# Centring and scaling the attended rows of a second graph layer with VectorE's three-operand instruction

### Which function is being tuned?

```
# layer 0: attention with four edge types, layer norm, feed-forward (GELU), layer norm -> features
q, k, v = heads(features @ Wq), heads(features @ Wk), heads(features @ Wv)   # 8 heads of 32
e = einsum('whqd,whkd->whqk', q, k)
e = where(e >= 0, e, 0.2 * e)
attn = softmax(where(adj > 0, e, NEG))
h = einsum('whqk,whkd->whqd', attn, v)            # back to rows of 256
out = layernorm(h, g1, b1)                        # (h - mean) * rsqrt(var + eps) * g1 + b1
out = concatenate([out, features]) @ Wffn.T
return layernorm(out, g2, b2) + features
```

### Which lines change?

The same arithmetic, (o1 - mean) * factor, is written as another instruction. Before, mean and factor were both scalars, one per partition. After, the mean remains a scalar, and the factor becomes a second tensor operand of 256 elements per partition, made by reading the one number repeatedly (a broadcast of the column). Waits, semaphores and the place in VectorE's order stay.

```
                     for g in range(G):
-                        V_.tensor_scalar(o1[:, g], o1[:, g], mv[:, g, 0:1], mv[:, g, 1:2], ALU.subtract,
-                                         ALU.mult).then_inc(S["o1_normed"], 1)
+                        V_.scalar_tensor_tensor(o1[:, g], o1[:, g], mv[:, g, 0:1], mv[:, g, 1:2].broadcast_to([P, D]),
+                                                ALU.subtract, ALU.mult).then_inc(S["o1_normed"], 1)
```

### What did one profiled run look like?

The page is one execution under the profiler, slowest core; times in us unless marked ns, Lnnn a source line. Parts: engine busy times, 40 slices in busy tenths (PEclk is TensorE's granted clock), DMA queues, the critical chain, the costliest instruction groups (busy, mean ns, idle before and its releaser), DMA issues.

```text
span 2362.9 us, 82437 instructions
## 1 busy us (share of the span) xinstructions
PE 2257.5 (96%) x30016; PEld 1832.1 (78%) x30016; DVE 2062.3 (87%) x5580; ACT 2133.4 (90%) x6027; POOL 2006.5 (85%) x2133
## 2 busy tenths in 40 slices
PE   4799999999999999999999999999999999999973
PEld 2578888877878878888888887888888888788762
DVE  5679999999999999999999998999999999899963
ACT  4699999999999999999999999999999999999962
POOL 5678888888988988988888888888888888888863
PEclk8899999999999999999999999999999999999996
DMA  6447767676676776767767777677676676776643
GB/s 169 81 83 124 124 120 125 117 128 121 121 126 119 123 129 115 124 124 120 121 121 129 120 122 128 114 124 131 112 126 125 118 122 122 127 123 120 113 82 63
DMA packets 950390, 280.97 MB, mean 119 GB/s; under 512 B 879073, under 2 KB 949473, under 8 KB 949986
## 3 DMA queue, kind: packets, MB, share of 16 engines
q1 hardware_dynamic: 946816, 273.32, 66.4%
q10 hardware_dynamic: 3170, 2.37, 0.3%
HBM read 40.12 MB, written 16.78 MB: 24 GB/s over the span
## 4 chain that ended last, share of the span: by engine, by line
PE 72%; POOL 6%; ACT 5%; DMA 3%; issue 3%; DVE 1%; SPq 1%; ACTq 0%; POOLq 0%; DVEq 0%
PE bank L475 56%; PE bank L576 8%; PE bank L543 5%; ACT p L775 2%; DMA yT<-x_rows 1%; DMA pT<-p1h 1%; PE bank L526 1%; POOL p0h L1222 1%; PE bank L506 1%; POOL x_rows L1222 1%; POOL p1h L1222 1%; POOL o_rows L1222 1%; ACT L775 1%; POOL x2b L1323 1%; POOL edge_rows L1247 1%
## 5 line engine op out<-in xcount | busy, mean ns | idle before, releaser
L989 DVE TENSOR_TENSOR pm<-pT,bank 128x4096 f16<-128x4096 f16 x256 | 570.3, 2269 | 3.3 <-DMA pT<-p0h 3.3
L475 PE MATMUL bank<-wv,xT 128*128 128x512 f16 (+1 forms) x2304 | 460.1, 345 | 0.0
L775 ACT ACTIVATE p<-bank,p_nmax 128x128 f32<-128x128 f32 x1024 | 365.2, 388 | 4.1 <-DVE p_nmax L980 3.4
L475 PE MATMUL bank<-yT,w 128*128 128x256 f16 x3072 | 358.5, 274 | 7.2 <-DMA yT<-x_rows 4.7
L1222 POOL TENSOR_TENSOR p0h<-p,p0h 128x512 f16<-128x512 f32 x256 | 298.5, 1166 | 59.6 <-ACT p0h L848 59.4
L475 PE MATMUL bank<-w,h 128*128 128x256 f16 x3072 | 347.4, 273 | 0.2 <-POOL h L1222 0.2
L475 PEld LDWEIGHTS bank<-wv,xT 128*128 128x128 f16 x2304 | 213.7, 98 | 163.0 <-issue 17.7
L475 PEld LDWEIGHTS bank<-yT,w 128*128 128x128 f16 x3072 | 296.1, 98 | 45.2 <-issue 10.5
L475 PEld LDWEIGHTS bank<-w,h 128*128 128x128 f16 x3072 | 301.4, 98 | 35.9 <-issue 0.3
L1222 POOL TENSOR_TENSOR h<-h_f,h 128x512 f16<-128x512 f32 (+1 forms) x257 | 300.7, 1170 | 25.4 <-ACT h L744 21.5
L762 ACT ACTIVATE p<-p,p_nmax 128x128 f32<-128x128 f32 x1024 | 318.6, 393 | 0.7 <-DVE p_nmax L974 0.7
(11 more groups left out here) (107 smaller groups left out, 5001.2 us busy)
## 6 DMA issues: line engine op xcount, KB each, us to landing
x_sb<-in_x_dram SPq DMA_DIRECT2D x64, 256.0 KB, 3.0
adj_i<-in_adj_dram SPq DMA_DIRECT2D x128, 128.0 KB, 2.7
out_dram<-x2b SPq DMA_DIRECT2D x64, 256.0 KB, 2.6
xT<-x_rows SPq DMA_TRANSPOSE x128, 3.1
pT<-p0h SPq DMA_TRANSPOSE x128, 4.7
oT<-o_rows SPq DMA_TRANSPOSE x128, 3.1
pT<-p1h SPq DMA_TRANSPOSE x128, 5.9
p<-in_L_gnn_W_dram ACTq DMA_DIRECT2D x1, 1024.0 KB, 5.8
```

Source lines behind the costliest of these rows:

```text
L475: last = nc.tensor.matmul(o, l, r, start=(first and k == 0), stop=(final and k == len(todo) - 1))
L775: last = nc.scalar.activation(p0[r % 2][:, g, c], ps(f"s0_{r}")[:, at:at + P], ACT.Exp, bias=p0_nmax[:, r, g, c:c + 1], accum_out=p0_sum[: ...
L989: V_.tensor_tensor(pm0[g][:, s], pT0[g][:, s].unsqueeze(1).broadcast_to([P, REL, HEADS, P]), edges[:, g].unsqueeze(2).broadcast_to([P, REL ...
```

### How fast was the old version?

| | |
|---|---|
| time, median of 3 runs | 2365.27 us (2363.1 to 2365.66) |
| profiled execution: its time / its span | 2364.65 us / 2362.9 us |
| TensorE (PE) busy | 2257.5 us, 96% |
| ScalarE (ACT) busy | 2133.4 us, 90% |
| VectorE (DVE) busy | 2062.3 us, 87% |
| GpSimd (POOL) busy | 2006.5 us, 85% |
| chain that ended last, by engine | PE 72%, POOL 6%, ACT 5%, DMA 3%, issue 3%, DVE 1% |

### What did the forecast say?

The prediction took TensorE to bound the kernel, so VectorE's saving of about 41 us would not show, leaving only the ends, between 1 us less and 0.3 us more. It forecast 2365.0 us, between 2361.5 and 2367.5.

### Did it help?

The kernel needs nearly the same time, 0.25% more.

The changed kernel takes 2368.4 us in the median of 16 runs (2364.98 to 2374.32), beside 2362.41 us (2359.14 to 2365.73) for the kernel before, also 16 runs. The ratio is 1.0025, with a 95% interval of 1.0018 to 1.0033: 0.25% slower, about 6 us. The profiled execution after took 2368.89 us, with a span of 2366.9 us, 4.0 us more than before. The 2365.27 us given above for the kernel before was the median of its first three runs; with all 16 it is 2.9 us less, and the loss is counted from there. One execution of a later kernel, the new form with the negated maximum made by a reduction, took 5750.65 us beside ten of 2359.27 to 2366.67 us, and its ratio leaves this slow one out.

What follows compares the result with a forecast made beforehand.

Steps and rivals of the forecast that it cites:

- TensorE bounds the kernel: Where the change acts, TensorE was put at 498.85 of 500 us busy between 800 and 1300 us, 498.27 between 1300 and 1800.
- a change on VectorE would not be seen: VectorE's saving of about 41 us stays hidden, TensorE having about 1 us idle per 500; within 0.2%, chance 0.91.
- the price of the new instruction: On VectorE, 128 instructions at about 0.48 us each, from PSUM rows of 488 and 482 ns: 62 us instead of 97.7.
- the reading of ScalarE's waits: Only ScalarE waited for the changed line, 7 times and 27.8 us in all, so no effect was expected there.
- The way to a slower kernel that the prediction named: At 2.5 us per instruction beside GpSimd, each pair exceeds VectorE's idle time by 0.5 us: about 2397 us; slower, chance 0.04.
- the end of the run: In the last two pairs, engines mostly idle, four instructions: between 1 us less and 0.3 us more.

### Why the kernel became slower although VectorE was to be relieved

TensorE bounds the kernel: this was right. It is busy over 498 of 500 us in the steady stretches of both kernels, and a step in which it does not stall lasts 34.75 us in both. From this the prediction concluded that a change on VectorE would not be seen. That holds for a gain only. The kernel got 0.25% slower (1.0018 to 1.0033), because the two changed instructions of each step, the pair, hand their rows on 0.20 us later. The engines that follow carry this on to three transposes by DMA, TensorE waits for those in some steps, and its waits grew from 4.7 to 7.2 us over the steady steps of the profiled executions.

The step that failed was the price of the new instruction: "With about 0.48 us each the group would cost 62 us, so VectorE loses about 41 us of work". It was taken from the same form on PSUM. (From the group's 97.7 us it would be 36 us less; the 41 come from the mean lengths, 128 times 0.805 us, which overlap in part.) Measured were 903 ns each and 110.4 us for the group, 12.7 us more than before. The rows that were at hand warned of it: the old form had a median of 414 ns and a longest of 1402 ns, so it was being held up, and the prediction noted that without asking by what. It is held up by GpSimd. When GpSimd was made to wait until the pair is done, the old instructions took 410 ns each and the new ones 481 ns; beside GpSimd's job, which reads and writes SBUF, the second of the pair takes 1.25 us in the old form and 1.38 in the new. The form changed, but not the collision; the new form lets GpSimd's job end 0.08 us later (1.27 in place of 1.19 us) and ends itself 0.28 us behind that job instead of 0.16. These 0.08 and 0.12 us together are the 0.20 us by which the pair is longer.

What the second operand holds is not the cause: with a stored row in place of the repeatedly read factor the instruction took 904 ns. The Trainium skill, SBUF — State Buffer, section Who interferes with whom, says that VectorE and GpSimd share one pair of SBUF ports as an exclusive lock, and that VectorE's instructions with two SBUF inputs as well as its two-scalar form can contend for it. The traces agree: all three lengths, 1.25, 1.38 and the 410 to 481 ns without a neighbour, are as a wait for GpSimd's job would make them. By that section an instruction with at most one SBUF input outside the faster modes, and the two-scalar form that also writes out an accumulator, stay clear; with the accumulator the instruction took 533 to 541 ns, though 120 of the 128 ran beside the same GpSimd job.

The second failed step was the reading of ScalarE's waits: that it had waited for this line only 7 times, 27.8 us in all, was taken as room. ScalarE had none. In all 64 steps of either kernel's trace it started on the rows 0.03 us after the end of the pair, and a filler of one small job ahead of it moved its next jobs by 0.01 us, so it had been standing there. With the pair 0.20 us longer, ScalarE starts 0.20 us later; GpSimd, which splits the same rows next, also; and VectorE's negated maximum of 16 columns, which ends with that GpSimd job, grows from 0.85 to 1.05 us in the typical step. By this second collision the lateness returns to VectorE, which had made up for it in a job that waits for TensorE, and reaches the two layer norms of the first layer, which VectorE makes next. Of the three transposes that TensorE waits for, that of the first norm's rows and that of the second layer's probabilities go out 0.19 and 0.20 us later, and the second norm's rows are ready for theirs 0.20 us later.

That this chain, and not VectorE's load, makes the loss, is shown by putting it in without the change. With the old instruction and three small fillers on ScalarE, the same rows and probabilities were 0.20 to 0.22 us late and the kernel took 1.0025 times as long (1.0016 to 1.0035), the loss of the change. With a filler behind the pair that made VectorE 0.20 us later the ratio was 0.9999; with the same filler, and ScalarE waiting for it (a late hand-over), 1.0038. Taking the lateness away took the loss away: with GpSimd waiting for the pair, the new form came to 0.9992 and the old to 0.9988 of the kernel before; with the negated maximum by a reduction, which took 158 to 164 ns every time, the new form came to 1.0001 and the old to 0.9992. How far each leg counts is told only roughly by the late hand-over together with that reduction: 1.0016, where the late hand-over alone had 1.0038. So between 0.37 and 0.58 of that loss, by which of the two old-form kernels it is counted from, runs through the second collision and the rest through ScalarE itself.

Why 0.20 us in each of 64 steps, 12.8 us, cost only about 6 us: TensorE waits for a transpose in some steps only, 15 times in the 58 steady steps after the change and 13 times before, and in the others the transposes still come in time. What scatters their arrival was not looked into.

The way to a slower kernel that the prediction named had the right place, three streams in SBUF beside GpSimd, but not the right mechanism: it let the loss begin only when VectorE has no idle time left, and named 2397 us for 2.5 us an instruction. VectorE still idles 36.8 of 500 us in the changed kernel. The loss began at once, through the engine that takes the result. For the end of the run the prediction put the difference between 1 us less and 0.3 us more; the drains, from the 58th final rows to the last, of the two profiled executions differ by 0.5 us, which is within their scatter.

### What carries over to other kernels?

An instruction whose shortest and longest duration are far apart may be waiting inside, as this one was: find out for whom before a price is taken for its replacement, and take the price from a row with the same operands in the same memory and the same neighbours. Where the bounding engine is full, ask of a change on another engine not only what it saves but when its result is handed on; an engine that follows within a few hundredths of a microsecond has no room even if it hardly ever counts as waiting. Two engines that collide can be set apart by a wait on the one that has time, which here made the two forms alike, and which is a quick test of whether a collision is the cause.

### What did the runs show of the hardware that was not expected?

A VectorE instruction on 16 columns can take 1 us: the negated maximum took 164 ns at the least, 848 ns in the median and 978 ns at the most before the change, and 1051 ns in the median after it; in the typical step it ended 0.03 us after a GpSimd job on SBUF. Before and after:

```profile
L974 DVE TENSOR_SCALAR p_nmax<-p_lmax x64: 164/848/978, 138.5 to 2325.0; 128x16 f32<-128x16 f32 x64
L974 DVE TENSOR_SCALAR p_nmax<-p_lmax x64: 166/1051/1112, 137.6 to 2327.7; 128x16 f32<-128x16 f32 x64
```

As a reduction it took 161 ns. With GpSimd held off, the two-scalar form on 128x256 in float32 takes 410 ns and the three-operand form 481 ns; the two-scalar form with an accumulated output takes 536 ns, with GpSimd's job beside it.
